# Graph attention on one core: segments that cross blocks are joined in parts of 312 and 80 blocks instead of 360 and 32

### What does this kernel compute?

```python
x_t = x @ W2.T
er = (x * att_r).sum(-1)[dst]
f_srt = concatenate([x[src], edge_attr], axis=-1) @ W1.T
e = leaky_relu(er + (f_srt * att_l).sum(-1), 0.01)
ex = exp(e - segment_max(e, dst)[dst])
alpha = ex / segment_sum(ex, dst)[dst]
h = segment_sum(x_t[src] * alpha[:, None], dst)
out = layernorm(h + bias) * ln_gamma + ln_beta
return layernorm(x + out)
```

### What does the change do?

The first part of the join is 4 x 78 = 312 blocks instead of 4 x 90 = 360, the second 80 instead of 32. `windows_and_masks` moves from group 66 to group 61, ahead of that group's round. The first part's `run_factors` moves to group 64, its spread to 63, its ends to 65, and its rows to 66, ahead of the last round. The halo rows go to other buffers. The second part's halo is read with three windows of 80 partitions instead of one of 96, and stored with one DMA instead of three. The indices of that part are laid out by group 8's store instead of ahead of the loop. Two windows that GpSimd issues among its gathers, `ar_windows` and `edge_windows`, move from gathers 119 and 130 to 121 and 135.

```diff
--- before.py
+++ after.py
@@ -97,17 +97,17 @@
         return us[0][0], us[0][1], us[-1][2]
 
 
-    SA = 90
+    SA = 78
     NJ, NZ = KB * SA, NB - KB * SA
-    LATE = NG - 2
-    assert blocks_in(LATE - 1) == (KB - 1, SA - 6, SA) and NZ * HALO <= P
+    WAIT, JOIN, LATE = NG - 7, NG - 4, NG - 2
+    assert blocks_in(JOIN - 1) == (KB - 1, SA - 6, SA) and NZ <= P
 
 
     ROUNDS_AT = {}
     for r, (k, b0, b1, lo) in enumerate(ROUNDS):
         n = min(n for n in range(NG) if blocks_in(n)[0] == k and blocks_in(n)[2] > b0)
         ROUNDS_AT.setdefault(n, []).append(r)
-    assert [ROUNDS[r][1] >= SA for r in ROUNDS_AT[LATE]] == [True] and max(ROUNDS_AT) == LATE
+    assert sorted(ROUNDS_AT)[-3:] == [WAIT, JOIN, LATE] and all(ROUNDS[r][1] >= SA for r in ROUNDS_AT[JOIN])
 
     CH = 2000
     NCH = EDGES // CH
@@ -124,7 +124,7 @@
     ar_rows = nc.dram_tensor("ar_rows", (P * 4 * EW, 1), f32).ap()
     rank_ar = nc.dram_tensor("rank_ar", (EP * EW + 2 * EW, 1), f32).ap()
     slots = nc.dram_tensor("slot_rows", (HROWS, D), f32).ap()
-    halo_rows = nc.dram_tensor("halo_rows", (HALO * NZ, 1), i32).ap()
+    halo_rows = nc.dram_tensor("halo_rows", (NZ, HALO), i32).ap()
     attr_rows = nc.dram_tensor("attr_rows", (EP * EW, DE), f32).ap()
 
     ctx = ExitStack()
@@ -164,7 +164,7 @@
         diag = sb("diag", [EP, 2, NB])
         hwin = sb("hwin", [EP, KB, HALO, 2])
         hidx = sb("hidx", [EP, KB, HALO], i32)
-        hidz = sb("hidz", [HALO * NZ, 1], i32)
+        hidz = sb("hidz", [NZ, HALO], i32)
 
 
         ce = sb("ce", [P, 17, 514])
@@ -247,10 +247,11 @@
         chain = ce[0:E1, 0:4, 0:NB]
         tops, run = (ce[0:E1, k, 0:NB + 1] for k in (4, 5))
         tlast, joined = (ce[0:E1, k, 0:NB] for k in (6, 14))
-        halo = prod[0:SA, 0:KB * HALO, :].rearrange("p (k h) f -> p k h f", h=HALO)
+        halo = arx[0:SA, 0:KB * HALO * D].rearrange("p (k h f) -> p k h f", h=HALO, f=D)
         fixed = prod[0:SA, KB * HALO:KB * HALO + KB, :]
-        fixedz, haloz = prod[0:NZ, KB * HALO + KB, :], prod[0:HALO * NZ, KB * HALO + KB + 1, :]
-        fixsq = yard[0:SA, 3840:3840 + KB * E1].rearrange("p (q f) -> p q f", f=E1)
+        fixedz = prod[0:NZ, KB * HALO + KB, :]
+        haloz = yard[0:NZ, 4620:4620 + HALO * D].rearrange("p (h f) -> p h f", f=D)
+        fixsq = yard[0:NZ, 3840:3840 + KB * E1].rearrange("p (q f) -> p q f", f=E1)
 
 
         def spreadp(q, n):
@@ -588,15 +589,6 @@
                              ).then_inc(s_half, 16)
 
 
-            sp.wait_ge(s_halo, 1)
-            with nc.allow_non_contiguous_dma(reason="one number for each partition"):
-                for h in range(HALO):
-                    sp.dma_start(halo_rows[h * NZ:(h + 1) * NZ, :].rearrange("(p k) w -> p (k w)", k=KB),
-                                 hidx[SA:EP, :, h]).then_inc(s_hz, 16)
-            sp.wait_ge(s_hz, 16 * HALO)
-            sp.dma_start(hidz[:, :], halo_rows[:, :]).then_inc(s_hz, 16)
-
-
             def x_rows(i):
                 sp.dma_start(part(xt[i % 3], i), node_rows(x, i)).then_inc(s_x[i % 3], 16)
 
@@ -612,24 +604,31 @@
                 sp.dma_start(slot_of[k, HALO:SB, b0:b1, :],
                              rowsu[n % 3][:, 0:banks, 0:j, :].rearrange("p b j f -> p (b j) f")
                              ).then_inc(s_hw[n % 3], 16)
-                if n == LATE:
+                if n == 8:
+
+                    sp.wait_ge(s_halo, 1)
+                    sp.dma_start(halo_rows.rearrange("(p k) h -> p (k h)", k=KB),
+                                 hidx[SA:EP, :, :].rearrange("p k h -> p (k h)")).then_inc(s_hz, 16)
+                    sp.wait_ge(s_hz, 16)
+                    with nc.allow_non_contiguous_dma(reason="three numbers for each partition"):
+                        sp.dma_start(hidz[:, :], halo_rows[:, :]).then_inc(s_hz, 16)
+                if n == JOIN - 1:
 
                     for b in range(3):
-                        sp.wait_ge(s_hw[b], 16 * len(range(b, LATE, 3)))
+                        sp.wait_ge(s_hw[b], 16 * len(range(b, JOIN, 3)))
                     sp.wait_ge(s_fu, 1)
                     sp.dma_start(slots[0:NJ * SB, :].rearrange("(q p s) f -> s p q f", q=KB, s=SB)[HALO], fixed
                                  ).then_inc(s_fa, 16)
             for b in range(3):
                 sp.wait_ge(s_hw[b], 16 * len(range(b, NG, 3)))
             sp.wait_ge(s_fu, 2)
-            late = slots[NJ * SB:NB * SB, :].rearrange("(q s) f -> s q f", s=SB)
-            sp.dma_start(late[HALO], fixedz).then_inc(s_fz, 16)
+            late = slots[NJ * SB:NB * SB, :].rearrange("(q s) f -> q s f", s=SB)
+            sp.dma_start(late[:, HALO, :], fixedz).then_inc(s_fz, 16)
             sp.wait_ge(s_hg, 16 * KB * HALO)
             sp.dma_start(slots[0:NJ * SB, :].rearrange("(p k s) f -> p k s f", k=KB, s=SB)[:, :, 0:HALO, :], halo
                          ).then_inc(s_fw, 16)
-            sp.wait_ge(s_hgz, 16)
-            for h in range(HALO):
-                sp.dma_start(late[h], haloz[h * NZ:(h + 1) * NZ, :]).then_inc(s_fw, 16)
+            sp.wait_ge(s_hgz, 16 * HALO)
+            sp.dma_start(late[:, 0:HALO, :], haloz).then_inc(s_fw, 16)
 
 
             for i in range(NT):
@@ -715,7 +714,7 @@
                 pool.wait_ge(s_rar, 16)
                 window(er0[:, 0:EW + 1], rank_ar[:, :], smi[0:EP, 0:1], s_ewin)
 
-            AT = {31: end_windows, 46: rank_rows, 54: node_windows, 62: halo_windows, 119: ar_windows, 130: edge_windows}
+            AT = {31: end_windows, 46: rank_rows, 54: node_windows, 62: halo_windows, 121: ar_windows, 135: edge_windows}
             assert max(AT) < ZONE
 
             pool.wait_ge(s_srcb, 1)
@@ -737,20 +736,21 @@
 
 
             for b in range(3):
-                pool.wait_ge(s_hw[b], 16 * len(range(b, LATE, 3)))
+                pool.wait_ge(s_hw[b], 16 * len(range(b, JOIN, 3)))
             pool.wait_ge(s_fa, 16)
             pool.wait_ge(s_halo, 1)
             for k in range(KB):
                 for h in range(HALO):
-                    window(halo[:, k, h, :], slots[:, :], hidx[0:SA, k, h:h + 1], s_hg)
+                    window(halo[:, k, h, :], slots[0:NJ * SB, :], hidx[0:SA, k, h:h + 1], s_hg)
             for b in range(3):
                 pool.wait_ge(s_hw[b], 16 * len(range(b, NG, 3)))
             pool.wait_ge(s_fz, 16)
-            pool.wait_ge(s_hz, 16 * (HALO + 1))
-            window(haloz, slots[:, :], hidz[:, :], s_hgz)
-
-
-            pool.wait_ge(s_fw, 16 * (1 + HALO))
+            pool.wait_ge(s_hz, 32)
+            for h in range(HALO):
+                window(haloz[:, h, :], slots[:, :], hidz[:, h:h + 1], s_hgz)
+
+
+            pool.wait_ge(s_fw, 32)
             pool.wait_ge(s_quad, 1)
             for i in range(NT):
                 np_, off, nj = TL[i]
@@ -892,7 +892,7 @@
                 deviation(st[n % 2][:, 0, 0:w], st[n % 2][:, 0, 0:w], tiny_bias).then_inc(s_dev, 1)
 
             for n in range(NG + 2):
-                if n == LATE:
+                if n == JOIN:
                     run_exps(1, 0, NJ)
                 for r in ROUNDS_AT.get(n, ()):
                     weights(r)
@@ -902,11 +902,11 @@
                 if 0 <= n - 1 < NG:
                     squares(n - 1)
                     roots(n - 1)
-                if n == LATE + 1:
+                if n == JOIN + 1:
 
                     act.wait_ge(s_fmm, 1)
                     for q in range(KB):
-                        ins = A.activation(fixsq[:, q, :], fixg(q // 2)[:, q % 2, D:G], ACT.Square,
+                        ins = A.activation(fixsq[0:SA, q, :], fixg(q // 2)[:, q % 2, D:G], ACT.Square,
                                            accum_out=sm[0:SA, 4 + q:5 + q])
                     ins.then_inc(s_fsq, 1)
                     act.wait_ge(s_fsq, 1)
@@ -1070,8 +1070,10 @@
                 ins.then_inc(s_cp, 1)
 
             for n in range(NG + 1):
+                if n == JOIN:
+                    to_all(1, SA, 0, NJ)
                 if n == LATE:
-                    to_all(1, SA, 0, NJ)
+                    pe.wait_ge(s_fsq, 1)
                 for r in ROUNDS_AT.get(n, ()):
                     scores(r)
                 if n < NG:
@@ -1081,9 +1083,8 @@
                     to_all(2, EP, NJ, NB)
                 if n:
                     through_weights(n - 1)
-                if n == LATE + 1:
+                if n == JOIN + 1:
                     pe.wait_ge(s_fin, 1)
-                    pe.wait_ge(s_cx, 2)
                     for q in range(KB):
                         ins = T.matmul(fixg(q // 2)[:, q % 2, :], joined[:, q * SA:(q + 1) * SA], w65[:, :],
                                        start=True, stop=True)
@@ -1504,28 +1505,31 @@
 
             for n in range(NG + 3):
                 rounds = ROUNDS_AT.get(n, ())
+                if n == WAIT:
+                    windows_and_masks()
+                if n == JOIN:
+                    run_factors(1, 0, NJ)
                 if n == LATE:
```

(17 more changed lines are left out.)

### What did one profiled run look like?

One profiled execution on the slowest core, in us unless ns is written; L12 is line 12 of the kernel. 1 busy time (PEld: TensorE's weight loads), 2 busy tenths in 40 slices (PEclk: granted clock), 3 DMA queues, 4 the chain that ended last, 5 costly groups with the idle time before them and its releaser, 6 DMA issues.

```text
span 946.3 us, 9925 instructions
## 1 busy us (share of the span) xinstructions
PE 376.8 (40%) x2274; PEld 351.9 (37%) x2274; DVE 776.2 (82%) x1781; ACT 533.6 (56%) x2027; POOL 627.2 (66%) x627
## 2 busy tenths in 40 slices
PE   1798799420668666666750654500000000000000
PEld 1688699400568666666750654400000000000000
DVE  7986999796787878988672779517899999999997
ACT  1322242000666666666842654503479999999997
POOL 4767887776777777777777750267777777776200
PEclk9996555555787777777965866555555555555555
DMA  5878448622533222332321320127756887887543
GB/s 204 308 230 308 145 125 306 175 81 40 177 68 74 65 61 63 71 68 63 76 53 35 68 51 14 42 63 243 246 175 227 299 282 254 291 308 261 180 154 146
DMA packets 90252, 144.35 MB, mean 153 GB/s; under 512 B 64746, under 2 KB 65817, under 8 KB 86252
## 3 DMA queue, kind: packets, MB, share of 16 engines
q1 hardware_dynamic: 62606, 86.76, 27.3%
q0 software_dynamic: 23120, 41.91, 16.4%
q10 hardware_dynamic: 4468, 15.07, 4.8%
HBM read 100.85 MB, written 46.03 MB: 155 GB/s over the span
## 4 chain that ended last, share of the span: by engine, by line
DVE 47%; POOL 19%; PE 13%; issue 9%; DMA 7%; ACT 4%; SPq 0%; DVEq 0%; POOLq 0%
POOL xs L735 14%; DVE prod L1559 8%; DVE xs L1552 6%; PE psA L1051 6%; DVE xs L1549 6%; DVE xs L1546 4%; PE psG L1062 4%; DVE xs L1545 3%; POOL xs L689 3%; DVE prod L1272 3%; DVE elb L1275 2%; DVE yard L1409 2%; ACT yard L885 2%; DMA xs<-in_x_dram 2%; DVE yard L1423 2%
## 5 line engine op out<-in xcount | busy, mean ns | idle before, releaser
L735 POOL DMA_INDIRECT xs<-in_x_dram,srcb x392 | 405.7, 1035 | 128.7 <-issue 126.3
L939 ACT ACTIVATE xs<-xs,arx 128x64 f32<-128x64 f32 (+1 forms) x748 | 249.6, 425 | 7.3 <-DVE arx L1567 7.3
L689 POOL DMA_INDIRECT xs<-slot_rows,qidx x196 | 194.6, 993 | 87.6 <-issue 57.6
L1051 PE MATMUL psA<-yard,xs 128*65 128x128 f32 x784 | 124.3, 320 | 27.5 <-DVE yard L1409 23.1
L1051 PEld LDWEIGHTS psA<-yard,xs 128*65 128x65 f32 x784 | 109.8, 167 | 31.9 <-DVE yard L1409 25.0
L1062 PE MATMUL psG<-w,yard 65*128 65x129 f32 x784 | 113.4, 300 | 0.0
L1062 PEld LDWEIGHTS psG<-w,yard 65*128 65x128 f32 x784 | 108.4, 218 | 0.0
L1409 DVE TENSOR_SCALAR yard<-iota,lrb,wb 128x128 f32<-128x128 f32 x392 | 106.0, 360 | 0.5
L872 ACT COPY yard<-psA 65x384 f32<-65x384 f32 x132 | 61.0, 462 | 72.2 <-PE psA L1051 52.6
L983 PEld LDWEIGHTS psG<-att,xs 128*128 128x128 f32 x416 | 91.3, 322 | 14.9 <-ACT xs L791 14.9
L983 PE MATMUL psG<-att,xs 128*128 128x2 f32 x416 | 87.1, 331 | 12.4 <-ACT xs L791 12.4
(11 more groups left out here) (256 smaller groups left out, 624.9 us busy)
## 6 DMA issues: line engine op xcount, KB each, us to landing
home<-in_x_dram SPq DMA_DIRECT2D x13, 1664.0 KB, 12.2
out_dram<-xs SPq DMA_DIRECT2D x13, 1664.0 KB, 6.8
slot_rows<-yard SPq DMA_DIRECT2D x64, 192.0 KB
xs<-in_x_dram ACTq DMA_DIRECT2D x23, 512.0 KB, 4.1
yard<-in_x_dram SPq DMA_DIRECT2D x14, 832.0 KB, 7.8
xs<-in_x_dram,srcb POOLq DMA_INDIRECT x392, 2.6
xs<-slot_rows,qidx POOLq DMA_INDIRECT x196, 3.6
attr_rows<-in_edge_attr_dram SPq DMA_DIRECT2D x1, 3125.0 KB, 20.4
```

Of the source, the lines that this page charges most:

```text
L689: gp.indirect_dma_start(to, None, table, bass.IndirectOffsetOnAxis(ap=numbers, axis=0)).then_inc(s, 16)
L735: gp.indirect_dma_start(xs[:, g % RING, 0:D], None, x[:, :], bass.IndirectOffsetOnAxis(ap=srcb[:, g:g + 1], axis=0)).then_inc(s_gs[c % GS] ...
L939: ins = A.activation(wt[i % WR][0:np_, j, :], wt[i % WR][0:np_, j, :], ACT.Identity, bias=fin[i % FN][0:np_, 2, j:j + 1], scale=fin[i % FN ...
L1051: ins = T.matmul(psA[0:E1, u % 2, j * BK:(j + 1) * BK], xs[:, (k * EP + b0 + j) % RING, :], hotw[u % 4][:, j, :], start=True, stop=True)
```

### What were the times without the change?

| what | before |
|---|---|
| time, median of 3 runs | 940.07 us (939.98 to 944.78) |
| the profiled execution's own time | 948.19 us |
| its span | 946.3 us |
| VectorE busy in the span | 776.2 us (82%) |
| GpSimd busy | 627.2 us (66%) |
| ScalarE busy | 533.6 us (56%) |
| TensorE busy | 376.8 us (40%) |

### What did the forecast say?

The prediction took the path from the last gather of source rows to the first node window as the limit: 610.2 + 3 - 3.5 + 10 = about 619.7 against 627.88, 8 us earlier, so 932 us, between 926 and 938.5.

### Faster or slower?

New time over old: 0.9944, so faster.

The changed kernel takes 937.5 us, the median of 20 runs, against 942.58 us for the kernel before in 20 runs. The ratio is 0.9944, with a 95% interval of 0.993 to 0.9957: about 5.3 us faster.

What follows compares the result with a forecast made beforehand.

Steps and rivals of the forecast that it cites:

- The end moves with the first node window: Behind the first node window (627.88 us before) 26 windows precede VectorE's limit; the end should move as much as that window.
- The twelve halo windows leave the path: Twelve windows, about 15 us, run during the last groups; second part's fixed rows to first node window then takes about 10 us.
- The wait of 46.49 us: GpSimd's idle time ahead of the twelve halo windows before the change, said to be waiting for the first part's fixed rows.
- The fixed rows of the second part come a net 3 us later in the pipeline: Second part's fixed rows, at 610.2 us before, come net 3 us later, the wider second part included.
- The saving from moving the masks: Moved masks and factors can fill a VectorE wait of 2.77 us, which the last round gains.
- The relief behind the last round: 1 us comes back where the matmuls no longer stand among the last groups.
- the term of about 7 us: Last round now comes behind the first part's ends, matmuls and fixed rows: about 7 us, estimated from their pieces.
- The masks fill a wait of 2.77 us: Masks and factors (572.13 to 585.06 us) are moved, not removed; the wait they can fill is 2.77 us.
- The wait of 3.69 us for the edge windows nearly vanishes: GpSimd's 3.69 us wait nearly vanishes behind five more gathers, which pace this stage; all that follows about 3.5 us earlier.
- 619.7: Forecast start of the first node window: 610.2 + 3 - 3.5 + 10, against 627.88 before, 8 us earlier.
- The prediction's other side: Masks and factors delay rounds and matmuls by 13 us, last round also awaits fixed rows, gathers give nothing: about 945 us.

### Why was the prediction right in its mechanism and wrong in its size?

The prediction was 8 us faster, at 932 us; the kernel became about 5.3 us faster, 937.5 us against 942.58 (ratio 0.9944, 0.993 to 0.9957). The main cause of the outcome: the way from the second part's fixed rows to the first node window became 8.74 us shorter (17.99 to 9.25 us), because the twelve halo windows of the first part now run while VectorE still works on the last groups; and a net 6.99 us of VectorE's work and waits, put ahead of the last round, took most of that back. So the join nets 1.75 us, and the larger part of what is left, 3.34 us in the trace, comes from a removed wait in the gathers.

- **The end moves with the first node window.** Right. From that window to the end of the span it is 318.4 us before and 318.7 after.
- **The twelve halo windows leave the path; about 10 us from the second part's fixed rows to the first node window.** Right: 9.25 us from the start of those rows, 8.97 from their end, from which the 10 us were counted. With those windows held back until the late rows were stored, and nothing else changed, the kernel took 953.65 us, 16.15 us more than the changed one, and the way was 24.4 us. So it is their overlap that counts. The wait of 46.49 us that the windows had before was put down to the first part's fixed rows; its row names the store of the last group's rows, issued at 605.53, 0.66 us behind the store of the fixed rows, so the row alone does not settle which of them it was.
- **The fixed rows of the second part come a net 3 us later in the pipeline.** This step failed: it was 6.99 us, from the round that waits 17 us for rows to those fixed rows (91.92 to 98.91 us). The saving from moving the masks was foreseen as 2.77 us, and is about 2.1: the round behind their new place, of group 61, starts 6.0 us later (24.64 us behind that earlier round before, 30.65 after), and 8.1 us of masks leave the stretch ahead of the last round. The relief behind the last round was foreseen as 1 us, and is 1.17 (24.83 to 23.66 us). What was mis-sized is the term of about 7 us for the first part's ends, matmuls and fixed rows ahead of the last round. It measured about 10.3: the last round begins 8.16 us later (67.09 to 75.25 us), and 2.1 us of that saving are in it. I had added up pieces of work, in a loop where each piece is handed from VectorE to TensorE to ScalarE and back, and VectorE's three waits in it come to 2.26 + 2.24 + 2.52 = 7.0 us. The first of them is for the factors, whose spread TensorE worked on before while VectorE was busy with the masks; with the masks moved away, VectorE waits for it. With the fixed rows put behind the last round, the trace lost 3.03 us on the way to the first node window; its time, 935.35 us, points the same way but does not settle it (ratio 0.9938, 0.9913 to 0.9962).

  The split is that of one pair of executions. In two more traces of kernels with the old join the round behind the masks' new place came 23.4 us behind the earlier one, and in two with the changed VectorE program 31.5 and 31.6, so there the masks' move saved next to nothing. The last round began 10.7 to 11.1 us later, and 3.07 us came back behind it instead of 1.17: VectorE's wait for the second spread was 2.17 us instead of 4.01, and TensorE's mean granted clock there 0.66 of full speed instead of 0.50 (1.2 GHz). The term of about 7 us is the one that was too small in all of them.
- **The masks fill a wait of 2.77 us.** About 2.1 us of it were filled, but it was the wrong wait to read. It also differs between executions: in two other traces with the same VectorE program that wait was 0.79 us and none. The wait that could hold all of the masks is the 17.93 us before the round five groups earlier, which the prediction used only for the gathers. With the masks there the kernel took 931.46 us, 6.0 us below the changed one.
- **The wait of 3.69 us for the edge windows nearly vanishes.** Right in the trace: 0.31 us, and the gathers from number 118 to 135 take 3.34 us less. What the prediction missed is that the change removes this wait twice. The store that the windows wait for shares its time with three stores of halo indices, which the change moves away too; with only these moved, and the windows at their old places, the wait was 0.31 us as well. The Trainium skill, "Trainium Kernel Development and Optimization", Key Constraints, says that DMAs from the SyncE, ScalarE and GpSimd queues all run on the same 16 engines and interleave; the trace agrees, with gathers landing in 4.4 us beside those stores and in 2.5 us with only these moved away. In time, the windows alone gave 940.04 us (ratio 0.9978, 0.996 to 0.9997) and the indices alone 941.25 us (0.9987, 0.997 to 1.0004): about 2 and 1 us by these ratios, though the first interval holds 3.4 too. Whether a rest is lost on the way, or the wait is shorter in executions that are not profiled, stays open; only one trace of the kernel before was taken.

The first node window came at 619.42 us in the trace, and the prediction had 619.7. That is chance: the profiled execution of the kernel before lost about 3 us in gathers that both kernels share, which made up for the 4 us that the prediction had too few.

The prediction's other side, about 945 us, had masks, factors and fixed rows delay the late rounds by 13 us with nothing from the gathers. 6.99 us of such a delay came, and the gathers gave something.

### What carries over to other kernels?

Work moved ahead of a wait is free only up to that wait: list all waits of the engine upstream, and put the work into one that holds all of it (8.2 us of masks cost 6.0 us at a wait of 2.8, and nothing at one of 17), and do not count on a short wait read from one execution. When a dependent step goes around several engines, count the waits of its round trips, not its pieces: here the waits were 7.0 us, 2.26 of them behind work that had hidden them until it was moved. And before two profiled executions are subtracted, check a stretch that the change does not touch; here such gathers alone differed by 3 us.

### What did the runs show of the hardware?

Three stores of 32 four-byte numbers each, written singly, took 10.5 us from their issue at 208.95 us until the load behind them could be issued at 219.43, and 9.5 us (287.0 to 296.5) where they stand at group 8 with the same layout. The changed kernel writes one row of 48 bytes from each of 20 partitions in one store instead, and there the load follows after 2.0 us (295.4 to 297.4). Though small, the three stores made the gathers beside them land in 4.4 us (median); with only these stores moved away, the gathers of that time landed in 2.5 us.
